# A first stage with unused products ahead, a weight split in four pieces, and a first pair of chunks written out

## What was changed

- TensorE first runs 30 products of a zeroed buffer (`rw`), whose results are not used, in bank 3 of `pj`.
- The identity is loaded by itself, then Wq, and the other constants after it.
- The first chunk's transposes run by tiles of rows, each as soon as it is normalised, and no longer by columns after all four.
- The high and low parts of Wq are made in four pieces with a semaphore each; ScalarE makes them in turn with the high parts of the first chunk. TensorE's first tile waits for each piece by itself.
- The first pair of chunks is written out ahead of the loop (which then runs twice), and in chunk 0 the transposes of chunk 1, with their high and low parts, stand one tile later: ahead of tiles 5, 6 and 7, and after tile 7.

```diff
--- before.py
+++ after.py
@@ -395,6 +395,7 @@
     NJ = 2 * G + TPC
     BANKS = 4
     FIRST_BANKS = 3
+    WARMING = 30
 
     beside = ((0,) * G + (1,) * G + (3,) * TPC, (1, 3, 3, 3, 2, 3, 3, 3, 3, 0, 0, 0))
     FIRST_ALONE = sum(beside[0][:2 * G])
...
@@ -507,8 +512,10 @@
 
             for j in range(TPC):
                 sp.dma_start(xs[0][:, j], x[j * P:(j + 1) * P, :]).then_inc(x_first[j], 16)
-            sp.dma_start(consts[:, :, :], t["cst"].rearrange("p (a n) -> p a n", a=5)).then_inc(consts_loaded, 16)
+            cst = t["cst"].rearrange("p (a n) -> p a n", a=5)
+            sp.dma_start(consts[:, 0], cst[:, 0]).then_inc(ident_loaded, 16)
             load_weight(0)
+            sp.dma_start(consts[:, 1:], cst[:, 1:]).then_inc(consts_loaded, 16)
             for dst, src in ((b_col[:, 0], t["bq"]),
                              (b_col[:, 1], t["bk"]),
                              (rw_raw[:, :, :], t["rwT"].rearrange("p (k e) -> p k e", k=KD)),
@@ -596,8 +603,13 @@
                 nc.gpsimd.tensor_tensor(w_lo[:, w], w_from[w][:, :, :], w_hi[w][:, :, :].bitcast(F32),
                                         ALU.subtract).then_inc(w_split, 1)
 
+            nc.gpsimd.memset(rw[:, :, :].bitcast(F32), 0.0).then_inc(warm_ready, 1)
             pool.wait_ge(xn_ready, TPC)
-            w_low(0)
+            for k in range(KD):
+                pool.wait_ge(first_hi, k + 1)
+                nc.gpsimd.tensor_tensor(w_lo[:, 0, k], w_raw[:, k], w_hi[0][:, k].bitcast(F32), ALU.subtract).then_inc(first_lo, 1)
+            pool.wait_ge(first_lo, KD)
+            pool.sem_inc(w_split, 1)
             w_low(1)
 
             pool.wait_ge(xn_ready, 2 * TPC)
@@ -689,19 +701,22 @@
             for p in range(2):
                 act.sem_inc(v_stored[p], 16)
             deviation(0)
-            w_high(0)
+            act.wait_ge(w_raw_loaded[0], 16)
             for k in range(KD):
+                nc.scalar.activation(w_hi[0][:, k], w_raw[:, k], ACT.Copy).then_inc(first_hi, 1)
                 x_high(0, 0, k, first=True)
+            act.wait_ge(first_hi, KD)
+            act.sem_inc(w_hi_done, 1)
             w_high(1)
             square_sums(0, 0)
             router_root(0)
             w_high(2)
             act.wait_ge(small_loaded, 16 * N_SMALL)
 
-            def chunk(c, par, ahead):
+            def chunk(c, par, ahead, late=0):
                 for g in range(2 * G):
-                    if ahead and g >= G:
-                        x_high(c + 1, 1 - par, g - G)
+                    if ahead and g >= G + late:
+                        x_high(c + 1, 1 - par, g - G - late)
                     qk_high(c, g)
                     if ahead and g == 0:
                         deviation(c + 1)
@@ -709,10 +724,14 @@
                         square_sums(c + 1, 1 - par)
                     if ahead and g == G:
                         router_root(c + 1)
+                for k in range(KD - late, KD):
+                    x_high(c + 1, 1 - par, k)
                 for j in range(TPC):
                     v_high(c, par, j)
 
-            with nc.scalar.Fori(0, NCH // 2 - 1) as i:
+            chunk(0, 0, True, late=1)
+            chunk(1, 1, True)
+            with nc.scalar.Fori(1, NCH // 2 - 1) as i:
                 chunk(2 * i, 0, True)
                 chunk(2 * i + 1, 1, True)
             chunk(NCH - 2, 0, True)
@@ -848,7 +867,7 @@
                 nc.vector.tensor_tensor(m_rows[:, 1], mp[0:QT, 0:P], m_rows[:, 0].bitcast(F32),
                                         ALU.subtract).then_inc(m_rows_ready, 1)
 
-            def chunk(c, par, ahead, last=False, first_maxima=None):
+            def chunk(c, par, ahead, last=False, first_maxima=None, late=0):
                 def beside(g):
                     for m in first_maxima[g] if first_maxima else ():
                         take_maximum(m)
@@ -856,8 +875,8 @@
                 if ahead:
                     norm_stats(c + 1, 1 - par)
                 for g in range(2 * G):
-                    if ahead and g >= G:
-                        x_low(c + 1, 1 - par, g - G)
+                    if ahead and g >= G + late:
+                        x_low(c + 1, 1 - par, g - G - late)
                     beside(g)
                     qk_low(c, g)
                     if ahead and g == 0:
@@ -870,6 +889,8 @@
                         take_rows(c)
                     if last and g == G + 3:
                         route(c, par)
+                for k in range(KD - late, KD):
+                    x_low(c + 1, 1 - par, k)
                 if not last:
                     take_rows(c)
                 for j in range(TPC):
@@ -883,7 +904,10 @@
                     route(c, par)
 
             start = step.n
-            with nc.vector.Fori(0, NCH // 2 - 1) as i:
+            chunk(0, 0, True, late=1)
+            chunk(1, 1, True)
+            assert step.n == start + STEPS_PER_PAIR, step.n
+            with nc.vector.Fori(1, NCH // 2 - 1) as i:
                 step.base, step.n = start + i * STEPS_PER_PAIR, 0
                 chunk(2 * i, 0, True)
                 chunk(2 * i + 1, 1, True)
@@ -918,7 +942,7 @@
                 nc.tensor.matmul(first_bank(m)[:, 0:w], q_st[0][0:ROW_MAX, qt * P:(qt + 1) * P],
                                  k_st[0][0:ROW_MAX, k0:k0 + w], start=True, stop=True).then_inc(m_scored, 1)
 
-            def tile(c, g, pairs, maxima=()):
+            def tile(c, g, pairs, maxima=(), opens=False):
 
                 pe.wait_ge(pj_used, NJ * c + g + 1)
                 if g == G:
@@ -928,9 +952,14 @@
                 for n in range(3):
                     for m in maxima[n:n + 1]:
                         maximum_tile(m)
-                    if n == 2 and g == 0:
-                        pe.wait_ge(w_split, 1)
                     for k in range(KD):
+                        if opens and n == 0:
+                            pe.wait_ge(first_hi, k + 1)
+                            pe.wait_ge(xh_ready, KD * c + k + 1)
+                        if opens and n == 1:
+                            pe.wait_ge(xl_ready, 2 + KD * c + k + 1)
+                        if opens and n == 2:
+                            pe.wait_ge(first_lo, k + 1)
                         lhsT, rhs = pairs(k)[n]
                         last = nc.tensor.matmul(pj[:, g % BANKS], lhsT, rhs, start=(k == 0 and n == 0),
                                                 stop=(k == KD - 1 and n == 2))
@@ -939,7 +968,7 @@
             def qk_tile(c, par, g, maxima):
                 w, cols = g // G, slice((g % G) * P, (g % G + 1) * P)
                 tile(c, g, lambda k: ((w_hi[w][:, k, cols], x_hi[par][:, k]), (w_hi[w][:, k, cols], x_lo[par][:, k]),
-                                      (w_lo[:, w, k, cols], x_hi[par][:, k])), maxima)
+                                      (w_lo[:, w, k, cols], x_hi[par][:, k])), maxima, opens=g == 0)
 
             def v_tile(c, par, j, maxima):
                 rows = slice(j * P, (j + 1) * P)
@@ -962,21 +991,28 @@
                     last = nc.tensor.transpose(pr[:, j * P:(j + 1) * P], logit_rows[:, j * P:(j + 1) * P], ident)
                 last.then_inc(r_ready, 1)
 
-            pe.wait_ge(consts_loaded, 16)
-            for k in range(KD):
-                transpose_x(0, 0, k, first=True)
-
-            def chunk(c, par, ahead, last=False, first_maxima=((),) * NJ):
-                pe.wait_ge(xl_ready, 2 + KD * (c + 1))
-                pe.wait_ge(w_hi_done, 1)
+            pe.wait_ge(warm_ready, 1)
+            for _ in range(WARMING):
+                nc.tensor.matmul(pj[:, BANKS - 1], rw[:, 0], rw[:, :, :].rearrange("p k n -> p (k n)"), start=True, stop=True)
+            pe.wait_ge(ident_loaded, 16)
+            for j in range(TPC):
+                pe.wait_ge(xn_ready, j + 1)
+                for k in range(KD):
+                    last = nc.tensor.transpose(turned_x(k, True)[:, j * P:(j + 1) * P], xs[0][:, j, k * P:(k + 1) * P], ident)
+                    if j == TPC - 1:
+                        last.then_inc(xt_ready, 1)
+
+            def chunk(c, par, ahead, last=False, first_maxima=((),) * NJ, late=0):
                 for g in range(2 * G):
-                    if ahead and g >= G:
-                        transpose_x(c + 1, 1 - par, g - G)
+                    if ahead and g >= G + late:
+                        transpose_x(c + 1, 1 - par, g - G - late)
                     if last and g == G:
                         router_rows(c, par)
                     if last and g == G + 2:
                         turn_logits(c)
                     qk_tile(c, par, g, first_maxima[g])
+                for k in range(KD - late, KD):
+                    transpose_x(c + 1, 1 - par, k)
                 if not last:
                     router_rows(c, par)
                 for j in range(TPC):
@@ -987,7 +1023,9 @@
                     if not last and j == 1:
                         turn_logits(c)
 
```

(8 more changed lines are left out.)

## What the kernel has to compute

```python
def reference(x, Wq, bq, Wk, bk, Wv, bv, Wo, bo, router_w, norm_w, gate_w, up_w, down_w):
    xn = layernorm(x)                                   # (2, 2048, 512)
    q, k, v = (heads(xn @ W + b) for W, b in ((Wq, bq), (Wk, bk), (Wv, bv)))
    scores = q @ k.T / sqrt(32) + alibi_bias            # causal, 16 heads
    attention = merge(softmax(scores) @ v) @ Wo + bo
    router_in = norm_w * xn * rsqrt(mean(xn * xn) + 1e-6)
    cw = normalised_top_2(softmax(router_in @ router_w.T))
    expert = (silu(xn @ gate_w[e]) * (xn @ up_w[e])) @ down_w[e]
    return x + attention + 4 * sum_e(cw[e] * expert)
```

## The kernel as it stood

| | us |
|---|---|
| median of three runs | 1922.96 (1918.37 to 1923.34) |
| the profiled execution | 1919.0 |
| its span | 1917.1 |
| TensorE busy | 1864.9 (97%) |
| VectorE busy | 1517.3 (79%) |
| ScalarE busy | 1418.7 (74%) |
| GpSimd busy | 1389.9 (72%) |

### Profiler output for the unedited kernel

How to read it: one execution, slowest core, us unless ns; L and a number is a source line. 1 busy time by engine, 2 the same in 40 slices (tenths; PEclk the granted TensorE clock), 3 DMA queues, 4 the chain that set the end, 5 groups by cost and what they waited for, 6 DMA issues and landing times. The chain is left out here.

```text
span 1917.1 us, 39441 instructions
## 1 busy us (share of the span) xinstructions
PE 1864.9 (97%) x8656; PEld 1440.4 (75%) x8657; DVE 1517.3 (79%) x3511; ACT 1418.7 (74%) x2797; POOL 1389.9 (72%) x1207
## 2 busy tenths in 40 slices
PE   6999999999999999999999999999989999999997
PEld 5787778777777777777777777777756777887875
DVE  5455456899999999999999899998978965665664
ACT  4233331999999999999999999999973335565654
POOL 5111112899999999999999999999947836666665
PEclk9999999999999999999999999999999999999998
DMA  8667776542332423324233242332316876556554
GB/s 265 209 226 269 256 246 226 140 119 64 91 91 64 118 63 91 92 63 119 63 89 94 63 119 63 91 92 63 97 52 193 258 207 118 103 105 107 104 98 66
DMA packets 119242, 242.13 MB, mean 126 GB/s; under 512 B 17633, under 2 KB 54369, under 8 KB 112897
## 3 DMA queue, kind: packets, MB, share of 16 engines
q1 hardware_dynamic: 101120, 205.84, 36.9%
q0 software_dynamic: 18080, 35.81, 10.5%
HBM read 139.28 MB, written 104.21 MB: 127 GB/s over the span
## 5 line engine op out<-in xcount | busy, mean ns | idle before, releaser
L1182 POOL TENSOR_TENSOR probs_lo<-probs,probs_hi 128x512 fp32r<-128x512 f32 x806 | 1011.9, 1296 | 53.6 <-ACT probs L1212 50.4
L1211 ACT ACTIVATE probs_hi<-s_ps 128x512 fp32r<-128x512 f32 x974 | 698.0, 717 | 26.3 <-DVE s_ps L1284 22.5
L1212 ACT ACTIVATE probs<-s_ps 128x512 f32<-128x512 f32 x920 | 641.6, 716 | 8.4 <-DVE s_ps L1284 5.8
L1263 DVE TENSOR_REDUCE m_part<-m_ps 128x1 f32<-128x512 f32 x744 | 477.5, 682 | 3.0
L1523 PE MATMUL s_ps<-q_st,k_st 100*128 100x512 f32 (+3 forms) x880 | 308.9, 384 | 6.4 <-DVE probs_lo L1271 5.5
L1507 PE MATMUL m_ps<-k_st,q_st 98*128 98x512 f32 (+2 forms) x840 | 291.3, 382 | 1.3 <-DVE v_raw L780 0.8
L1543 PE MATMUL o_ps<-probs_lo,v_split 128*96 128x512 f32 (+3 forms) x750 | 276.9, 370 | 0.0
L1542 PE MATMUL o_ps<-probs_hi,v_split 128*96 128x512 f32 (+3 forms) x750 | 275.6, 375 | 0.0
L1260 DVE CUSTOM_DVE_ANT_0 m_ps<-m_ps,mask_row 128x128 f32<-128x128 f32 x496 | 244.0, 492 | 15.9 <-PE m_ps L1507 7.4
L1523 PEld LDWEIGHTS s_ps<-q_st,k_st 100*128 100x128 f32 x880 | 162.7, 190 | 66.2 <-ACT probs L1212 19.0
L627 POOL TENSOR_TENSOR v_rows<-v_raw,v_rows 128x512 fp32r<-128x512 f32 x32 | 41.3, 1293 | 231.0 <-ACT v_rows L683 231.0
(11 more groups left out here) (239 smaller groups left out, 3730.5 us busy)
## 6 DMA issues: line engine op xcount, KB each, us to landing
v_d<-v_rows SPq DMA_DIRECT2D x7, 3072.0 KB, 9.4
v_split<-v_d SPq DMA_DIRECT2D x22, 768.0 KB, 8.3
k_st<-k_hi_d SPq DMA_DIRECT2D x44, 256.0 KB
q_st<-q_hi_d SPq DMA_DIRECT2D x44, 256.0 KB
xn_d<-xs SPq DMA_DIRECT2D x8, 1024.0 KB, 11.7
q_hi_d<-qk_hi SPq DMA_DIRECT2D x32, 256.0 KB, 7.9
q_lo_d<-qk_lo SPq DMA_DIRECT2D x32, 256.0 KB, 7.9
k_hi_d<-qk_hi SPq DMA_DIRECT2D x32, 256.0 KB, 3.4
```

Of the source, the lines that this page charges most:

```text
L1182: nc.gpsimd.tensor_tensor(*low_operands(u), ALU.subtract).then_inc(lo_ready_pool, 1)
L1211: nc.scalar.activation(probs_hi[:, P_SLOT[u]], scores, ACT.Exp, scale=SCALE)
L1212: nc.scalar.activation(scores if kind == "Q" else probs[:, P_SLOT[u]], scores, ACT.Exp, scale=SCALE).then_inc(p_ready, 1)
L1263: V.tensor_reduce(top, scores, AX.X, ALU.max).then_inc(m_taken, 1)
```

## Measured

About level: a run takes 0.26% less time than it did.

The changed kernel takes 1913.57 us (median of 17 runs, 1910.02 to 1920.34); beside it the kernel before took 1919.18 us (17 runs, 1914.85 to 1923.52). The ratio is 0.9974 with a 95% interval of 0.9965 to 0.9983: 5.0 us less, between 3.3 and 6.7 us.

The account below looks back on a forecast made before the run. TensorE was taken as almost always busy after the first 48 us, so savings there reach the end: 3.8 us, less 0.8 us if the clock falls, off 1922.96 us; predicted 1919.2 us, range 1914.5 to 1924 us.

Parts of the forecast that it names:

- the later transposes: Second chunk's transposes after tile 4: tile 4 runs from 28.8 us, value tiles start at 44.3 instead of 48.09 us, 3.8 us.
- The sum: Whole kernel: 3.8 us from the later transposes, less 0.8 us if the clock falls, so 3.0 to 3.8 us saved.
- the start of the subtraction: The time of the kernel before, 1922.96 us, from which 3.0 to 3.8 us were taken off.
- The written-out pair: First pair of chunks written out: no term in the sum, only a risk from code fetched on all engines.
- The beginning: Up to tile 0: x turned ready some 2.5 us earlier, tile 0 ends 1.5 to 2 us earlier, by itself worth nothing.
- VectorE's chain sets tile 4: Tile 4 needs the bank VectorE frees only at 28.78 us, after GpSimd's second subtraction; that chain hardly moves.
- The doubt whether the shorter gap would also bring the clock down: TensorE after the shorter gap: if the clock falls to 0.50 as before, 0.8 us goes back.
- It reaches the end: After the first 48 us TensorE is almost always busy, so the saving should reach the end nearly whole.
- The way to the other side: Extra pair's code fetched on all engines, a later stage in another rhythm: 1926 us; chance 0.06 for slower.

## Review

### Why the prediction missed, and where it was right

**The main cause.** The gain comes from the transposes of the second chunk standing one tile later, together with the first pair of chunks written out, which that needs. With these two alone the kernel took 1913.85 us, a ratio of 0.9973 (0.9964 to 0.9982); the whole change has 1913.57 us and 0.9974 (0.9965 to 0.9983). With the pair written out and nothing else it took 1916.65 us, 0.9989 (0.9978 to 1.0), so the later transposes are worth 2.8 us of it, and the first value tile starts 2.8 us earlier too (44.69 instead of 47.48 us). The changed kernel with its transposes at their old place took 1918.56 us, 0.9998 (0.9987 to 1.0008). In the kernel before, TensorE waits 3.86 us for the second chunk's normalised rows, with tile 4 behind the transposes in its stream and free to run from 28.78 us; the change lets tile 4 run in that time.

```profile
31.74 0.65 PE L905 MATMUL xt<-consts,xs 128*128 128x128 f32 x4 [3.86 <-DVE xs L753]
```

**The time.** 1919.2 us was predicted with a range of 1914.5 to 1924 us; 1913.57 us was measured, below the range. The sum had taken 3.0 to 3.8 us off, and 5.0 us (3.3 to 6.7 us) were measured, so 3.8 us is within what the ratio allows. The step that failed is the start of the subtraction: 1922.96 us, the median of three runs from 1918.37 to 1923.34 us. Over 17 runs the kernel before has 1919.18 us. The same sum from there gives 1915.4 us, and the range moved with it reaches from 1910.7 to 1920.2 us. The spread of three runs, 5 us, was as large as the whole effect, and the profiled execution's own 1919.0 us had said as much.

Two terms of the sum were off as well, in opposite directions, and it is luck that they partly offset each other. The later transposes were put at 3.8 us and are worth 2.8 us. The written-out pair stood in the sum at nothing and has 2.1 us of gain by its ratio (0 to 4.2 us).

**The beginning: right that it is worth nothing, wrong in its size.** Without the new beginning the gain is the same within the noise (a ratio of 0.9973 against 0.9974). It was forecast that tile 0 would end 1.5 to 2 us earlier, and that this would not matter. It ended 0.4 us earlier, at 18.91 us instead of 19.32 us (16.44 us and 12 products, the next tile's first product starting at 19.32 us). The transposes came out 3.1 us earlier (11.84 instead of 14.94 us), but TensorE then got one product a microsecond from ScalarE's eight alternating operations, its granted clock fell to 0.50 from 15.0 us to 18.4 us, and eight products took 3.04 instead of 1.86 us. The forecast had left this clock out: without the 1.2 us that it cost, tile 0 would have ended some 1.6 us earlier (an estimate from these figures). It cost nothing in the end, as TensorE still waited 1.02 us for the bank of tile 4. Nor do the 30 unused products show in the time: without them the ratio is 0.9971 (0.9959 to 0.9984).

**VectorE's chain sets tile 4: right.** The bank was forecast to come free at 28.78 us as before; it came at 28.44 us, and tile 4 started at 28.49 us. The 0.34 us need no part of the new beginning on TensorE: VectorE's normalisation itself began 0.46 us earlier (8.77 instead of 9.23 us), which varies by up to 0.7 us between executions. The cause of the late chain was read rightly too. The operation on four numbers a partition takes 1.93 us before (20.46 to 22.39 us) and ends with GpSimd's subtraction (17.75 us and 4.61 us: 22.36 us); after the change it takes 1.62 us and again ends with that subtraction (17.04 us and 4.60 us: 21.64 us; VectorE 21.68 us). GpSimd's subtraction before:

```profile
17.75 4.61 POOL L596 TENSOR_TENSOR w_lo<-v_raw,w_hi 128x2048 fp32r<-128x2048 f32 x1
```

and after the change:

```profile
17.04 4.60 POOL L603 TENSOR_TENSOR w_lo<-v_raw,w_hi 128x2048 fp32r<-128x2048 f32 x1 [0.54 <-ACT w_hi L662]
```

The Trainium skill, page "SBUF — State Buffer", section "SBUF: two separate sides", says that a VectorE operation in a two-port mode shares a pair of ports with GpSimd, held by one of them for a whole instruction while the other is blocked. The traces agree in the times, though they don't show the operation's mode; most plainly in the changed kernel with its transposes at their old place, where the same kind of operation lasted 4.00 us and ended at 44.08 us, 0.03 us behind two memsets of GpSimd.

**The later transposes: right in mechanism, a little too large.** The first value tile was forecast at 44.3 us, 3.8 us earlier; it came at 44.91 us instead of 48.09 us, 3.2 us earlier, in an execution whose normalisation had begun 0.46 us earlier: without that head start it would be 2.7 us. The forecast had no wait behind tile 4. A wait of 1.09 us stands ahead of the third group of transposes (39.36 us), for a low part that VectorE makes late, as its reckoning of the router's roots stands before it; so tile 7 ended at 42.61 us, where 42.0 us had been forecast. Two things make up the gain. One is the idle time itself, of which 1.0 us is left in front of tile 4. The other is the clock: before, tile 4 ran at 0.50 for the most part and took 4.42 us (32.15 to 36.57 us); after the change the clock is 1.00 from 28.5 to 38 us and tile 4 takes 2.88 us. With the transposes left at their place and unused products put into the gap, tile 4 took 2.86 us instead of 4.06 us, and the router's products behind tile 7 started 1.35 us earlier. The doubt whether the shorter gap would also bring the clock down was settled by the trace: 1.0 us of idle time did not. The Trainium skill, page "TensorE: Matmul & The Clock Gate", section "Why this matters for your kernels", advises against longer idle gaps between products within a kernel, lest the clock falls to its lower level. The traces agree, with a granted clock of 0.50 (1.2 GHz) behind gaps of 3.86, 3.74 and 3.90 us and of 1.00 (2.4 GHz) behind those of 1.02 and 0.71 us.

**It reaches the end: right, with more on top that is not explained by the change.** The 3.2 us at the first value tile are 3.85 us at the last chunk's router products and 5.7 us in the spans of the two profiled executions. The parts in between differ from execution to execution: from the first to the last chunk's router products the eight traces have 260.0 to 262.5 us, and from there to the end 1606.5 to 1611.8 us, the changed kernel's being the shortest. So the traces show 3.2 to 3.9 us up to the end of the first stage, some 0.5 us of it from the earlier start of the normalisation; whether the rest up to the 5.0 us of the ratio is real is open, as the interval begins at 3.3 us.

**The way to the other side** was that code for one more pair must be fetched and a later stage falls out of step, for 1926 us. With the pair written out and nothing else the kernel took 1916.65 us, ratio 0.9989 (0.9978 to 1.0). There is no sign of a loss. The interval holds a gain of 0 to 4.2 us, so a gain of its own is likely and its size open. What the traces show of it lies in the first stage: from the first to the fourth chunk's router products the kernel before takes 115.3 us, and all seven kernels with the pair written out 113.7 to 114.6 us. These are single executions, and why the written-out code would be quicker is open.

### What to carry to other kernels

An engine's stream is in order, so look for the instruction that waits and ask what behind it could already run: here moving each group of four transposes one tile down was worth 2.8 us of the 5.0 us, and the shortened beginning nothing that the runs show, because the other engine's chain decides when tile 4 may start. Count a TensorE gap like these of 3.7 to 3.9 us twice, once for the idle time and once for the half clock behind it, which was 1.2 us on the next tile and 1.35 us further on. Write a step that only prepares another, such as a loop unrolled in part, into the sum with a term of its own, and measure it alone. And take the level of before from as many runs as can be had: three runs that spread by 5 us don't carry a forecast of 4 us.

### What the runs showed of the hardware

The granted clock of the records doesn't show every slow stretch. The unused products at the very beginning of the changed kernel, in windows:

```profile
1.30:5.00 3.70, 3.61 (x9) 2.89 (x10) 1.33 (x2) 1.26 (x1) 0.03 (x1) 1.00 0.84 255
5.00:8.00 3.00, 3.00 (x15) 2.46 (x14) 2.08 (x10) 0.20 (x1) 0.00 (x0) 1.00 0.89 288
```

Nine products of 512 columns fill 3.61 us (some 0.4 us each), and then fifteen fill 3.00 us (some 0.2 us each; a product on the edge of two windows is counted in both), both at a recorded 1.00. In the same way the first chunk's transposes follow each other at 0.22 us with nothing ahead of them and at 0.11 us behind the products, with 1.00 in the records of both. And with only the transposes moved, four products took 1.87 us (15.93 to 17.80 us) at a recorded 1.00. Rates by the starts of the products have to be read beside the clock. The Trainium skill, page "TensorE: Matmul & The Clock Gate", section "Seeing it yourself", warns that clock events in a trace have been seen to be unreliable; by these rows that holds here.

Also not expected: Wv's load was issued earlier (16.58 instead of 17.81 us) and landed later. ScalarE could start on it at 25.16 us instead of 24.02 us, 8.6 us from issue to landing instead of 6.2 us. The earlier issue isn't the reason: in the changed kernel with its transposes at their old place the load was issued at 17.42 us and took 8.7 us, and with only the later transposes it was issued at 17.60 us and took 6.4 us. The long times (8.6 to 9.0 us) stand in the three kernels that run the unused products first, and 6.2 to 6.6 us in the five that don't, one of which has the new order of loads as well. By what way the products would do that is open.
